# Output projection and shared expert of a transformer layer put into one loop, with single PSUM banks

### Which function is being tuned?

```python
# attention output of all heads, per token
x = layernorm(x + attn @ Wo + bo)                       # x: (4, 2048, 256)

def ffn(x):                                             # x: (T, 256)
    scores = sigmoid(x @ gate_w.T)                      # 32 experts, 8 groups of 4
    sc = scores + e_bias
    group_scores = top_k(sc by group, 2).sum(-1)        # the best 4 groups stay
    topk_idx = top_k(where(group kept, sc, 0), 6)
    topk_w = scores[topk_idx]; topk_w = topk_w / sum(topk_w) * 2.5
    moe_out = sum over chosen e of topk_w * (relu(x @ up_w[e].T) ** 2 @ down_w[e].T)
    shared = relu(x @ shared_up_w.T) ** 2 @ shared_down_w.T    # 512 inner channels
    return moe_out + shared
x = layernorm(x + ffn(x))
```

### What does the change do?

`route` and `shared` become one function with one block and one barrier. In the loop over the tiles, six steps of the shared expert are issued at steps 16, 18, 19, 21, 22 and 24 on TensorE, and at the same or earlier places on ScalarE and GpSimd; the other ten follow behind the loop. To fit eight PSUM banks, `ap`, `wp`, `xp` and the sums `o` have one bank or one set where they had two, so each waits for the reader of the tile (or of the group of four steps) just before. `counted`, `placed` and `numbered` move from steps 10, 11, 12 to 12, 14, 15, and the four `outputs` are spread over VectorE's chain. Several SBUF buffers are laid over others, the weights are loaded with the shared expert's quarter first, and the load of the routed rows waits for the last split tile.

```diff
@@ route and shared become one function
+    FILL = (16, 18, 19, 21, 22, 24)
+    COUNT = 12
-    COUNT = 2 * NS + SKEW
...
-        ap_ = [pb(f"ap{n}", [P, CH], f32, ph) for n in range(2)]
-        wp_ = [pb(f"wp{n}", [P, CH], f32, ph) for n in range(2)]
-        xp_ = [pb(f"xp{n}", [P, 2 * CH], f16, ph) for n in range(2)]
+        ap, wp = (pb(n, [P, CH], f32, ph) for n in ("ap", "wp"))
+        xp = pb("xp", [P, 2 * CH], f16, ph)
+        few, pos = ap, wp
         lg = pb("lg", [P, CH], f32, ph)
...
-        o = [[pb(f"o{n}{k}", [P, 2 * D], f32, ph) for k in range(2)] for n in range(2)]
-        pos = pb("pos", [P, NT * NE], f32, ph)
-        few = pb("few", [P, CH], f32, ph)
+        o = [pb(f"o{k}", [P, 2 * D], f32, ph) for k in range(2)]
...
@@ TensorE, one step of the shared expert
-                        if at_first and n >= 2:
-                            pe.wait_ge(s_t2, 2 * (n - 1))
+                        if at_first and n:
+                            pe.wait_ge(s_t2, 2 * n)
@@ TensorE, the loop over the tiles
+                for s in range(NT + 10):
+                    if s < NT:
+                        i = s
-                        if i >= 2:
-                            pe.wait_ge(s_al, i - 1)
+                        if i:
+                            pe.wait_ge(s_al, i)
...
+                    if 2 <= s < NT + 2:
+                        i = s - 2
+                        pe.wait_ge(s_al, i + 1)
-                        if i >= 2:
-                            pe.wait_ge(s_y1, i - 1)
+                        if i:
+                            pe.wait_ge(s_y1, i)
...
+                    if 8 <= s < NT + 8:
+                        i = s - 8
+                        pe.wait_ge(s_xl, i + 1)
-                        if i >= 2:
-                            pe.wait_ge(s_xe, i - 1)
+                        if i:
+                            pe.wait_ge(s_xe, i)
...
+                    if s in FILL:
+                        if s == FILL[0]:
+                            pe.wait_ge(s_wsh, 16)
+                        expert(FILL.index(s))
+                for s in range(len(FILL), STEPS + SKEW):
+                    for at, part in ((COUNT, counted), (COUNT + 2, placed), (COUNT + 3, numbered)):
+                        if s == at:
+                            part()
+                    expert(s)
@@ ScalarE
+                    if s in FILL:
+                        expert(FILL.index(s))
+                for s in range(len([f for f in FILL if f < NT + 6]), len(FILL)):
+                    expert(s)
+                act.wait_ge(s_lg, NT)
+                nc.scalar.activation(score[:, :, :], ...)
+                for s in range(len(FILL), STEPS + 1):
+                    expert(s)
@@ GpSimd
+                for i in range(NT):
+                    pool.wait_ge(s_xh, i + 1)
+                    nc.gpsimd.tensor_tensor(x_hl[:, i, D:2 * D], x1v[:, i, :], x_hl[:, i, 0:D], ALU.subtract).then_inc(s_xl, 1)
+                    if i + 6 in FILL:
+                        expert(FILL.index(i + 6))
+                for s in range(len([f for f in FILL if f < NT + 6]), STEPS + 1):
+                    expert(s)
@@ VectorE, behind the loop over the tiles
+                outputs(0)
+                dve.wait_ge(s_sig, 1)
                 link(V.tensor_tensor(bsc[:, :, :], score[:, :, :], ...))
...
                 link(*[V.match_replace(erep[:, i, :], etop[:, i, :], masked[:, i, :], -BIG) for i in range(NT)])
+                outputs(1)
                 V.tensor_scalar(chosen[:, :], ...).then_inc(s_chosen, 1)
...
-                for n in range(2):
-                    outputs(n)
                 dve.wait_ge(s_count, 1)
...
                 V.tensor_copy(tiles_b[:, :], tiles[:, 0:1].to_broadcast([NE, P])).then_inc(s_tiles, 1)
+                outputs(2)
...
-                for n in range(2, NC):
-                    outputs(n)
+                outputs(3)
```

More of the change, by code:

```diff
@@ L212, in layer @@
                     score = sb("score", [P, NT, NE], f32, ffn_ctx)
-                    route(nc, sb, pb, sems, retire, b, x, w_dram, w_all, attn, wo_w, b_hl, ones, gate_w, id32, id16, x1, x1t, x_hl, score)
-                    shared(nc, sb, pb, sems, retire, b, w_all, b_e, ones, earlier, upto, below, number, full,
-                           x1, x1t, x_row, score, slot[b % 2], tile_e[b % 2], acc_dram[b % 2], attn, x_slots[(b - 1) % 2], s_xr)
+                    route(nc, sb, pb, sems, retire, b, x, w_dram, w_all, attn, wo_w, b_hl, ones, gate_w, id32, id16, x1, x1t, x_row, x_hl, score,
+                          b_e, earlier, upto, below, number, full, slot[b % 2], tile_e[b % 2], acc_dram[b % 2], x_slots[(b - 1) % 2], s_xr)
                 if b:
@@ L842, in adding, with route @@
     return block * width + t, k
-def route(nc, sb, pb, sems, retire, b, x, w_dram, w_all, attn, wo_w, b_hl, ones, gate_w, id32, id16, x1, x1t, x_hl, score):
+def route(nc, sb, pb, sems, retire, b, x, w_dram, w_all, attn, wo_w, b_hl, ones, gate_w, id32, id16, x1, x1t, x_row, x_hl, score,
+          b_e, earlier, upto, below, number, full, slot, tile_e, acc_dram, x_slots, s_xr):
     f32, f16 = mybir.dt.float32, mybir.dt.float16
     ACT = mybir.ActivationFunctionType
+    AX = mybir.AxisListType
+    NB, SKEW = 3, 2
+    STEPS = NC * NS
+    FILL = (16, 18, 19, 21, 22, 24)
+    COUNT = 12
     ph = ExitStack()
@@ L851, in route @@
         xin = sb("xin", [P, NT, D], f32, ph)
-        ah = [sb(f"ah{n}", [P, D], f16, ph) for n in range(3)]
-        al = [sb(f"al{n}", [P, D], f16, ph) for n in range(3)]
+        a_hl = sb("a_hl", [P, 6 * D], f16, ph)
+        ah, al = ([a_hl[:, (3 * m + n) * D:(3 * m + n + 1) * D] for n in range(3)] for m in range(2))
         st = sb("st", [P, NT, 6], f32, ph)
@@ L858, in route @@
         rstd = sb("rstd", [P, NT], f32, ph)
-        ap_ = [pb(f"ap{n}", [P, CH], f32, ph) for n in range(2)]
-        wp_ = [pb(f"wp{n}", [P, CH], f32, ph) for n in range(2)]
-        xp_ = [pb(f"xp{n}", [P, 2 * CH], f16, ph) for n in range(2)]
+        ap, wp = (pb(n, [P, CH], f32, ph) for n in ("ap", "wp"))
+        xp = pb("xp", [P, 2 * CH], f16, ph)
+        few, pos = ap, wp
         lg = pb("lg", [P, CH], f32, ph)
-        (s_x0, s_x1, s_x2, s_x3, s_at, s_ah, s_al, s_w, s_y1, s_st, s_mv, s_sd, s_eps, s_rs, s_n, s_xt, s_xh, s_xl, s_xe, s_lg, s_sig, s_wall) = S = sems(
-            ph, "r_x0", "r_x1", "r_x2", "r_x3", "r_at", "r_ah", "r_al", "r_w", "r_y1", "r_st", "r_mv", "r_sd", "r_epsd", "r_rs", "r_n", "r_xt", "r_xh",
-            "r_xl", "r_xe", "r_lg", "r_sig", "r_wall")
@@ L866, in route @@
[L866 to L895, removed]
-                        if i >= 2:
-                            pe.wait_ge(s_al, i - 1)
[L898 to L903, removed]
-                        if i >= 2:
-                            pe.wait_ge(s_y1, i - 1)
[L906 to L917, removed]
-                        if i >= 2:
-                            pe.wait_ge(s_xe, i - 1)
[L920 to L978, removed]
-                        nc.vector.tensor_tensor(x1v[:, i, :], wp_[i % 2][:, 0:D], xin[:, i, :], ALU.add).then_inc(s_y1, 1)
-                    if s >= 9:
-                        i = s - 9
-                        dve.wait_ge(s_xt, i + 1)
-                        nc.vector.tensor_copy(x1p[:, :, i * P:(i + 1) * P], xp_[i % 2][:, 0:2 * D].rearrange("p (q t) -> p q t", t=P)).then_inc(s_xe, 1)
-                    if 3 <= s < NT + 3:
-                        i = s - 3
-                        dve.wait_ge(s_y1, i + 1)
-                        nc.vector.bn_stats(st[:, i, :], x1v[:, i, :]).then_inc(s_st, 1)
-                        dve.wait_ge(s_st, i + 1)
-                        nc.vector.bn_aggr(mv[:, i, :], st[:, i, :]).then_inc(s_mv, 1)
@@ L990, in route @@
-        retire(S)
-def shared(nc, sb, pb, sems, retire, b, w_all, b_e, ones, earlier, upto, below, number, full,
-           x1, x1t, x_row, score, slot, tile_e, acc_dram, attn, x_slots, s_xr):
-    f32, f16 = mybir.dt.float32, mybir.dt.float16
-    ACT = mybir.ActivationFunctionType
-    AX = mybir.AxisListType
-    NB, SKEW = 3, 2
-    STEPS = NC * NS
-    COUNT = 2 * NS + SKEW
-    ph = ExitStack()
-    with ph:
         bsc = sb("bsc", [P, NT, NE], f32, ph)
-        pmax = sb("pmax", [P, NT, NGR, 2], f32, ph)
+        a_32 = a_hl[:, :].bitcast(f32)
@@ L1007, in shared @@
+        wgt = a_32[:, 0:NT * NE].rearrange("p (i e) -> p i e", e=NE)
+        pmax = a_32[:, NT * NE:3 * D].rearrange("p (i g a) -> p i g a", g=NGR, a=2)
         psum2 = sb("psum2", [P, NT, NGR, 2], f32, ph)
@@ L1015, in shared @@
         erep = sb("erep", [P, NT, NE], f32, ph)
-        wgt = sb("wgt", [P, NT, NE], f32, ph)
         wsum = sb("wsum", [P, NT], f32, ph)
         chosen = sb("chosen", [P, NT * NE], f16, ph)
-        place = sb("place", [P, NT, NE], f32, ph)
+        place = bsc
         ptop = sb("ptop", [P, NT, 8], f32, ph)
@@ L1026, in shared @@
         passed = sb("passed", [NE, P], f16, ph)
```

(189 more changed lines are left out.)

### What does the profiler show before the change?

One profiled execution on the slowest core, in us unless ns is written; L12 is line 12 of the kernel. 1 busy time (PEld: TensorE's weight loads), 2 busy tenths in 40 slices (PEclk: granted clock), 3 DMA queues, 4 the chain that ended last, 5 costly groups with the idle time before them and its releaser, 6 DMA issues. The chain is left out here.

```text
span 3249.3 us, 66407 instructions
## 1 busy us (share of the span) xinstructions
PE 2608.6 (80%) x23308; PEld 1278.5 (39%) x23308; DVE 2416.3 (74%) x5824; ACT 1892.2 (58%) x3062; POOL 1456.9 (45%) x1399
## 2 busy tenths in 40 slices
PE   7999998889999787689999887768999978757600
PEld 3322334432223456542223356633222345647600
DVE  6889966589897557588998466778999755767734
ACT  4467784446778537645778635654677843656600
POOL 1244443313343267303555357511455526728866
PEclk9789998779999899878999899977999989989955
DMA  2333344100110339701232238921223243979943
GB/s 65 137 118 118 127 157 179 50 9 38 42 56 31 151 100 331 242 27 22 41 43 38 62 141 270 299 88 34 34 42 44 34 166 107 330 261 271 286 131 118
DMA packets 243275, 393.03 MB, mean 121 GB/s; under 512 B 21120, under 2 KB 207360, under 8 KB 240384
## 3 DMA queue, kind: packets, MB, share of 16 engines
q1 hardware_dynamic: 174784, 262.91, 23.9%
q0 software_dynamic: 68160, 125.88, 15.5%
HBM read 200.49 MB, written 187.70 MB: 119 GB/s over the span
## 5 line engine op out<-in xcount | busy, mean ns | idle before, releaser
L789 DVE TENSOR_REDUCE mxp<-mx 128x1 f32<-128x512 f32 (+3 forms) x2304 | 1370.5, 653 | 212.2 <-PE mx L590 117.6
L694 ACT ACTIVATE pt<-sc 128x1024 f32<-128x1024 f32 (+3 forms) x1280 | 1095.0, 896 | 499.2 <-PE sc L612 489.5
L586 PE MATMUL mx<-ks,qs 48*128 48x512 f16 (+3 forms) x2560 | 817.4, 379 | 57.4 <-DVE mxp L789 28.4
L627 PE MATMUL pv<-pt,vs 128*32 128x512 f32 (+3 forms) x5120 | 632.1, 567 | 4.7 <-POOL pt L765 2.5
L612 PE MATMUL sc<-qs,ks 50*128 50x512 f16 (+3 forms) x2560 | 599.6, 361 | 35.3 <-ACT pt L694 35.0
L765 POOL TENSOR_SCALAR_AFFINE_SELECT pt<-pt 128x512 f32<-128x512 f32 x256 | 162.4, 634 | 1026.7 <-ACT pt L694 1026.1
L586 PEld LDWEIGHTS mx<-ks,qs 48*128 48x128 f16 x2560 | 211.8, 96 | 689.1 <-DVE mxp L789 625.0
L1348 POOL DMA_INDIRECT x_slots<-x_row,slot x288 | 300.5, 1043 | 108.6 <-issue 101.4
L1378 DVE COPY wt<-w_all 128x1024 f16 x512 | 220.1, 440 | 169.7 <-issue 133.3
L750 POOL DMA_INDIRECT acc<-y_slots,slot x192 | 297.0, 1547 | 54.8 <-issue 53.0
L1280 PE MATMUL px<-id,attn 128*128 128x128 f16 x2048 | 142.4, 225 | 189.3 <-DVE xt L1394 111.3
(11 more groups left out here) (169 smaller groups left out, 3483.6 us busy)
## 6 DMA issues: line engine op xcount, KB each, us to landing
attn<-x_slots SPq DMA_DIRECT2D x128, 576.0 KB
y_slots<-ys SPq DMA_DIRECT2D x128, 512.0 KB
x_slots<-empty SPq DMA_DIRECT2D x64, 576.0 KB, 4.9
w_all<-w_dram SPq DMA_DIRECT2D x16, 2304.0 KB, 19.7
w_dram<-w_out POOLq DMA_DIRECT2D x12, 768.0 KB, 3.9
xs<-xt SPq DMA_DIRECT2D x16, 512.0 KB, 4.3
xin<-x SPq DMA_DIRECT2D x16, 512.0 KB, 6.0
acc_dram<-x SPq DMA_DIRECT2D x16, 512.0 KB, 2.6
```

The costliest lines, as they stand in the source:

```text
L586: mm = nc.tensor.matmul(mx[at % NMX][:, i * w:(i + 1) * w], qs[lo:lo + M_ROW, q0:q0 + P], ks[lo:lo + M_ROW, kcol(c) + c0:kcol(c) + c0 + w] ...
L627: mm = nc.tensor.matmul(pv[32 * h:32 * h + 32, r:CH], vs[:, QGR[c], j, :], pt[k % NP][:, h, r:CH], start=(j == 0), stop=(k in ends), tile_ ...
L694: nc.scalar.activation(pt[k % NP][:, 2 * pair:2 * pair + 2, r:CH], sc[at % NSC][:, :, 0:CH - r], ACT.Exp, scale=DH ** -0.5).then_inc(s_ex, 1)
L789: nc.vector.reduce_max(mxp[c % 2][:, piece, col:col + 2 * len(heads) - 1:2], mx[at % NMX][:, 0:len(heads) * w].rearrange("p (h w) -> p h w ...
```

### What were the times without the change?

| what | value |
|---|---|
| time, median of 3 executions | 3264.59 us (3249.73 to 3269.22) |
| profiled execution: its own time, its span | 3251.03 us, 3249.3 us |
| PE, DVE, ACT, POOL busy, share of the span | 80%, 74%, 58%, 45% |
| first sequence: first matmul of `route` | 502.7 us |
| first sequence: first matmul of `shared` | 543.7 us |
| first sequence: last `outputs` of `shared` | 597.27 us, two of 0.685 us |
| granted TensorE clock, 503 to 512 us | 0.50 |
| granted TensorE clock, 515 to 521 us | 1.00 |
| residual sum `x<-wp,xin` of one tile on DVE | 417 ns |
| eight matmuls of `wp` of one tile, at full clock | 0.97 us from the first to those of `xp` behind them |
| granted TensorE clock, 530 to 543.5 us | 0.81 |

### Faster or slower?

Change in run time: +1.3%.

The changed kernel takes 3302.38 us (median of 4, 3289.49 to 3304.88). The ratio to the kernel before is 1.0128, with a 95% interval of 1.0104 to 1.0153: slower by over 1%, outside the range of the prediction. The profiled execution took 3289.49 us, its span is 3287.7 us, 38.4 us more than before.

The account below looks back on a forecast made before the run. The shared expert was taken as bound by TensorE (busy 49.57 of 54.5 us). Savings of 7 to 8 us less the losses left about 1 us per sequence, hence 3258 us, 8 times in 10 between 3236 and 3282 us.

Parts of the forecast that it names:

- The cost of single banks in the tile loop: Tile loop: sum, eight matmuls, sum takes about 1.8 us, hidden in late tiles but not the first ten; 3 to 4 us.
- The wait for the single set of sums: At the ninth down step TensorE waits 2 to 3 us per sequence until VectorE has run its chain and frees the sums.
- the router's chain: On VectorE, from the scores to the choice: 13.1 us, and 1.3 us more before the sums are free.
- The gain of merging: Shared expert and tail of the tile loop: filling the tail and removing one barrier saves 7 to 8 us per sequence.
- the filled tail: Tail of the tile loop with six expert steps inside: 21 us where 11 us were, including about 2 us of GpSimd waits.
- the part behind the logits: After the filled tail: ten expert steps, three counting parts and the drain, about 36 us where 53 us were.
- The third loss: ScalarE and GpSimd waiting in order cost about 1 us per sequence.
- The way to slower that was named: Single banks hold all 16 tiles 0.7 us longer, 11 us per sequence; with the sums' wait, 6 us slower each: 3289 us.

### Why was the prediction wrong?

The forecast was 3258 us, no change within 1%; the kernel got slower by 1.28% (ratio 1.0128, 1.0104 to 1.0153), to 3302.38 us. The main cause is the single PSUM banks. With second banks given back both to the stages `ap` and `wp` of the tile loop and to the sums `o`, and nothing else of the merging undone, the kernel took 3249.20 us, and the changed function 100.05 us per sequence instead of 112.6 us (102.7 us before the change). One of the two alone gave back 7.3 us (`ap` and `wp`) or 3.7 us (the sums) of these 12.6 us.

- **The cost of single banks in the tile loop was the step that failed.** It was put at 3 to 4 us per sequence. It was 8.0 us: the first early up step of the shared expert came so much later than with two banks for `ap` and `wp` (39.2 against 31.2 us after the first load); with those two banks alone the kernel took 3265.41 us instead of 3302.38. The forecast counted waits alone and had no term for a longer stretch at the low clock. But that stretch ended 24 to 26 us after the first load instead of 7 to 12 us. Before, TensorE was busy without a gap (5.00 of 5 us) when the granted clock rose to 2.4 GHz; with single banks it was busy for 2.98 of the first 5 us and 4.31 to 4.82 of each 5 us behind them, with gaps of 0.18 to 0.26 us ahead of most projections and one of 0.47 us, and stayed at 1.2 GHz. It rose when a stretch without a gap had come there too (5.00 of 5 us from 521.14 us on).
- **That the clock is a cause, and not only the chain, is shown by a run that added work.** With all banks single and four useless matmuls behind the transposes of each of the first ten tiles, the clock rose at 7.0 to 8.4 us, the first up step came 4.2 us earlier, and the kernel took 3287.97 us, 14 us less. The rest of the 8.0 us, 3.8 us, is the serial chain of sum, matmuls and sum together with the cost of those matmuls; the two were not separated.
- **The Trainium skill, on the page TensorE: Matmul & The Clock Gate, section "A second HAM failure mode: psum-queue depth-cycling", tells of a kernel that cycles through PSUM banks, idles often in small gaps between groups of matmuls, and loses throughput as its clock goes down and up.** The trace here agrees in that gaps as small as 0.2 us went with a lost high level; it differs in that the clock did not go back and forth in the tile loop but stayed low for 25 us.
- **The wait for the single set of sums was undersized.** The mechanism was right: TensorE waits until VectorE has come through the router's chain. 2 to 3 us were forecast, 6.33 us came, and the 5.5 us behind it ran at a granted clock of 0.64. The chain was taken as 13.1 us, its length before; it took 16.3 us, since four of its first instructions now ran beside a busy GpSimd and took 1.13 to 1.37 us instead of 0.28 to 0.43 us. And it began 1.65 us behind the last logits (561.13 to 562.78 us), a step that the forecast left out. A second set of sums alone took the kernel to 3279.35 us, 3.7 us less per sequence; 2.26 us of the wait moved to the counting, which needs the choice. Whether one set would do if VectorE read the sums in the middle of its chain was not tested.
- **The Trainium skill, on the page SBUF — State Buffer, section "Who interferes with whom", says that a VectorE instruction with two SBUF inputs contends with a GpSimd instruction that reads SBUF, and that the ports they share are an exclusive lock.** The rows agree: these four have two inputs in SBUF, `psum` took 0.42 us beside an idle GpSimd and 1.37 us beside a busy one, and each of the four ended 0.15 to 0.28 us after the GpSimd instruction beside it.
- **The gain of merging was oversized.** 7 to 8 us per sequence were forecast for the filled tail and the barrier. With both kinds of banks double again the function was 2.7 us shorter than before the change. The steps did fit into the tail as counted: about 21 us were forecast for the filled tail, and from the first early up step to the end of the logits it took 20.9 us, in the changed kernel and with the banks double again. But the part behind the logits was put at about 36 us and took 41.4 us to the last sums even with the banks double (first sequence). It was counted without the router's choice, for which TensorE still waited 2.26 us, and without the low clock after that wait (2.93 us instead of 1.80 for fifteen matmuls of the count, 2.00 us instead of 1.46 for an up step).
- **The sum.** Forecast: 7.5 us gained, 3.5, 2.5 and 1 us lost, nearly zero. Measured: 2.7 us gained, 12.6 us lost to the single banks, so 9.9 us per sequence slower, 39.6 us in four, where the span grew by 38.4 us. The third loss, 1 us for engines that wait in order, was not measured by itself.
- **The way to slower that was named was the right place with another mechanism.** It put 0.7 us on each of 16 tiles (3289 us), and slower by over 1% got a tenth of the chances. The late tiles at full clock lost only 0.10 us each (2.00 us on average instead of 1.90). Most of the loss was made while the clock was low: there a tile took 2.6 to 2.8 us, once 3.2 us, where it had taken 2.35 us at the low clock before, and 1.3 to 1.9 us as soon as the clock was up.

### What carries over to other kernels?

A second PSUM bank in a short loop can buy more than the wait that it hides. Before taking it away, look at where the granted clock rises in that loop, and ask what it costs if it rises later because the engine has gaps; here gaps of 0.18 to 0.47 us in most of the tiles went with 25 us at the low level. When work moves ahead of a chain on another engine, follow that chain to its new place: what runs beside it there, and who now waits for its end. And banks that lie idle in one part of a merged loop can serve another part: here the sums' banks as second banks of the tiles, and the tiles' banks as a second set of sums, with eight banks in use in all, turned a ratio of 1.0128 into 0.9967.

### What did the runs show of the hardware?

- The granted clock stayed at 0.50 for 24 to 26 us in each of four sequences of the changed kernel. In the first of them TensorE was busy for 2.98 of the first 5 us and for 4.31 to 4.82 of each 5 us behind them. Just before it rose, TensorE had been busy for 5.00 of 5 us in this kernel, in the one before and in the one with two banks for the tiles, and for 3.00 of 3 us in the one with useless matmuls. Once up, it stayed up in that one with TensorE busy for only 3.66 of the next 5 us.
- The loads of the same stretch were equally dense in both kernels (about 225 GB/s in the first 5 us, 401 to 442 GB/s behind them), so they do not tell the two apart.
- Four short VectorE instructions with two SBUF inputs took 0.7 to 1.0 us longer beside a busy GpSimd; the smallest took four times its own time (1.13 us instead of 0.28). The choice itself shows the reverse: it took 0.92 us before, beside a busy GpSimd, and 0.42 us after, when GpSimd had run out of work.
